# Post-norm block of attention and a four-bit FFN: start, seam and end written out as fixed instruction orders on every engine

**Profile.** One profiled execution on the slowest core, in us unless ns is written; L12 is line 12 of the kernel. 1 busy time (PEld: TensorE's weight loads), 2 busy tenths in 40 slices (PEclk: granted clock), 3 DMA queues, 4 the chain that ended last, 5 costly groups with the idle time before them and its releaser, 6 DMA issues.

```text
span 225.1 us, 3807 instructions
## 1 busy us (share of the span) xinstructions
PE 178.2 (79%) x1019; PEld 122.4 (54%) x1019; DVE 183.7 (82%) x460; ACT 161.4 (72%) x350; POOL 120.8 (54%) x152
## 2 busy tenths in 40 slices
PE   0797799988999995858546799999898989877750
PEld 0133357654656663747323377777676767666640
DVE  0039999999999998983869999999999999999100
ACT  2155869696888876543055578999999999988772
POOL 0004564656527343552031656777878788859941
PEclk9999679999999999785958799999999999999997
DMA  5994000000000000000000000000000000000112
GB/s 178 322 305 118 0 0 4 0 1 3 0 0 0 0 0 1 4 0 0 0 0 0 0 0 6 21 5 24 23 23 23 23 23 23 23 23 25 38 40 55
DMA packets 7332, 7.52 MB, mean 33 GB/s; under 512 B 592, under 2 KB 5904, under 8 KB 7184
## 3 DMA queue, kind: packets, MB, share of 16 engines
q1 hardware_dynamic: 7312, 7.29, 10.7%
HBM read 5.20 MB, written 2.10 MB: 32 GB/s over the span
## 4 chain that ended last, share of the span: by engine, by line
DVE 57%; issue 16%; PE 13%; ACT 7%; DMA 2%; POOL 1%; DVEq 1%; SPq 1%; ACTq 0%; POOLq 0%
DVE cum L798 6%; DVE ps L943 6%; DVE ps L930 5%; DVE a_sb L766 3%; DVE x L817 3%; DVE mid L804 3%; DVE stats L788 2%; DVE x_norm L924 2%; DVE ps L890 2%; DVE ps L945 2%; DVE wr L849 2%; DVE x_sum L934 2%; DVE block_inv L928 2%; PE ps L459 2%; DVE v_sb L856 2%
## 5 line engine op out<-in xcount | busy, mean ns | idle before, releaser
L1074 POOL TENSOR_TENSOR h_round<-h_magic,h_sum 128x704 f32<-128x704 f32 x16 | 26.8, 1677 | 6.9 <-DVE h_sum L912 6.7
L459 PE MATMUL ps<-wdT,hqT 128*128 128x130 f32 (+1 forms) x192 | 27.1, 276 | 2.0 <-ACT hqT L658 2.0
L459 PEld LDWEIGHTS ps<-wdT,hqT 128*128 128x128 f32 (+1 forms) x192 | 25.0, 190 | 5.4 <-ACT hqT L658 2.6
L1052 POOL TENSOR_TENSOR b_q<-x_round,block_scale 128x256 f32<-128x256 f32 x16 | 9.9, 620 | 32.1 <-DVE x_round L937 32.1
L1026 POOL TENSOR_TENSOR u_sb<-wr,grow 128x256 f32<-128x256 f32 x16 | 11.3, 730 | 27.6 <-DVE wr L849 24.7
L486 PE MATMUL ps<-wgT,xqT 128*128 128x352 f32 x64 | 24.4, 508 | 1.4 <-ACT xqT L645 1.4
L490 PE MATMUL ps<-wuT,xqT 128*128 128x352 f32 x64 | 22.6, 478 | 0.7 <-DVE h_sum L912 0.7
L1058 POOL TENSOR_TENSOR b_q<-h_round,block_scale 128x704 f32<-128x704 f32 x16 | 22.2, 1385 | 0.2
L450 PE MATMUL ps<-consts,b_q 128*128 128x128 f32 (+1 forms) x96 | 13.9, 281 | 9.8 <-POOL b_q L1058 8.1
L361 PE MATMUL ps<-xT,wqkv 128*128 128x512 f32 (+1 forms) x16 | 11.5, 811 | 9.4 <-DMA gates<-gate_cols 6.0
L798 DVE TENSOR_TENSOR_SCAN cum<-log_gates 128x128 f32<-128x128 f32 x32 | 17.8, 617 | 0.7 <-ACT log_gates L550 0.4
(11 more groups left out here) (136 smaller groups left out, 518.1 us busy)
## 6 DMA issues: line engine op xcount, KB each, us to landing
out<-y_out SPq DMA_DIRECT2D x16, 128.0 KB, 1.8
xT<-x_by_feature SPq DMA_DIRECT2D x1, 1536.0 KB, 7.9
xT<-x_by_feature SPq DMA_DIRECT2D x2, 256.0 KB, 3.5
wqkv<-w_qkv SPq DMA_DIRECT2D x1, 192.0 KB, 2.4
consts<-const SPq DMA_DIRECT2D x1, 192.0 KB, 4.2
w_raw<-w_down SPq DMA_DIRECT2D x1, 176.0 KB, 3.9
w_raw<-w_gate SPq DMA_DIRECT2D x1, 128.0 KB, 3.3
w_raw<-w_up SPq DMA_DIRECT2D x1, 128.0 KB, 3.2
```

What stands on the lines that cost most here:

```text
L459: pe.matmul(ps_dn[:, t, :], hqT[0:rows, o, t, c, :], wdT[0:rows, c, :], start=(c == 0), stop=False, skip_group_check=True)
L1074: gp.tensor_tensor(h_round[:, :], h_magic[:, :, :].rearrange("p t f -> p (t f)"), h_sum[:, :, :].rearrange("p t f -> p (t f)"), ALU.subtra ...
```

**Starting point.**

| | before |
|---|---|
| median of 3 runs | 225.99 us (224.22 to 226.78) |
| profiled execution, its own time / its span | 226.88 us / 225.1 us |
| mean granted TensorE clock | 0.933 of full speed |
| busy: TensorE / VectorE / ScalarE / GpSimd | 178.2 / 183.7 / 161.4 / 120.8 us |
| chain that ended last, share of VectorE | 57% |
| GpSimd's scaling of a batch (L1058), 128x704, 16 times | 1385 ns each |
| VectorE's normalisation of a batch (L930), 128x704, 16 times | 899 ns each |

**Reference program.**

```python
# x: (16, 256, 128), 2 heads of 64; FFN width 352; quantisation in blocks of 16
q, k, v = heads(Wq), heads(Wk), heads(Wv)
k = k / max(norm(k), 1e-12)
rho = (1 - sigmoid(Wl * k + bl)) * sigmoid(Wg * k + bg)      # decay, per feature
S = rho * S + (1 - rho) * outer(v, k); y = q @ S             # scan over 256 tokens
x = layernorm(x + y @ Wo.T)
def fp4(z):                                                  # per block of 16
    scale = max(max|z| / 6, 1e-12)
    return nearest(|z / scale|, [0, .5, 1, 1.5, 2, 3, 4, 6]) * sign(z) * scale
h = silu(fp4(x) @ fp4(w_gate).T) * (fp4(x) @ fp4(w_up).T)
x = layernorm(x + fp4(h) @ fp4(w_down).T)
```

**Change tried.** The loop over attention steps is unrolled and every stage becomes a function of its own. Start, seam and end are now lists of stage calls, one list per engine. Of the loops, groups 4 to 7 have a new order of stages on every engine with new distances between them, and the FFN loop keeps its order and begins at step 10 in place of step 8 after three unrolled steps. Further:

- two queues issue the first loads, TensorE no longer waits for constants and gate columns before its first projection, and it runs 8 matmuls on a zeroed tile while the loads are under way;
- the FFN's PSUM banks are laid out anew, so that its first pairs can use the banks of the scores, and the first two batches keep their maxima in SBUF;
- the weights are rounded as the activations are: Square on ScalarE to BF16, then two sums on VectorE; their normalisation moves from GpSimd to VectorE;
- the last batch's rounding and scaling run on VectorE, and the judgement of the decay range comes later.

```diff
 @block.sync
   sp.dma_start(wqkv, ...)
-  sp.dma_start(xT[:, 0, :], ...)
   sp.dma_start(consts, ...)
-  sp.dma_start(gates, ...).then_inc(S["loaded_w"], 16)
-  sp.dma_start(xT[:, 1, :], ...)
+  sp.dma_start(gates, ...).then_inc(S["loaded_g"], 16)
   ...
 @block.tensor
-  pe.wait_ge(S["loaded_w"], 32)
-  pe.wait_ge(S["loaded_c"], 16)
+  pe.wait_ge(S["warm"], 1)
+  for _ in range(8):
+      pe.matmul(ps[:, 3, :], warm[:, 0:P], warm[:, :], start=True, stop=True)
+  pe.wait_ge(S["loaded_w"], 16)
   ...
+  k_proj(0, 0); sum_squares(0, 0); v_proj(0, 0); q_proj(0, 0)
+  k_proj(1, 1); scores(0, 0, 1); sum_squares(1, 1); scores(0, 0, 0)
   ...
+  for j in range(4, GROUPS):
+      step(j, j % 2)
+  scores(6, 0, 0); turn_u(5, 1); q_proj(7, 1); v_proj(7, 1); y_sums(5, 1); turn_gate_up()
+  scores(7, 1, 1); o_proj(5, 1); scores(7, 1, 0); turn_u(6, 0); y_sums(6, 0)
+  turn_x(0, 0); turn_down_weight(); gate(0, 0); turn_x(1, 1); up(0, 0); o_proj(6, 0)
+  gate(1, 1); up(1, 1); turn_u(7, 1); y_sums(7, 1); o_proj(7, 1); turn_x(2, 0)
   ...
 @block.scalar
+  act.dma_start(xT[:, 0, :], ...); act.dma_start(w_raw[:, 3:5, :], ...)
+  act.dma_start(w_raw[:, 6:9, :], ...); act.dma_start(xT[:, 1, :], ...)
   ...
+  square_k(0, 0); log_ss(0, 0); root_k(0, 0); exp_lam(0, 0); exp_gam(0, 0)
+  copy_q(0, 0); log_decay(0, 0); square_k(1, 1); square_w()
   ...
 @block.vector
-  v.tensor_scalar(wt.bitcast(I32), w.bitcast(I32), EXP_BITS, None, ALU.bitwise_and)
-  v.tensor_scalar(wc, wt, ROUND_GAIN, ROUND_GAIN, ALU.mult, ALU.max)
+  v.tensor_tensor(blocks(w), blocks(w), over_blocks(w_inv), ALU.mult)         # norm_w
+  v.scalar_tensor_tensor(out=wt, in0=w_step, scalar=STEP_BASE, in1=w, op0=ALU.add, op1=ALU.add)       # sum_w
+  v.scalar_tensor_tensor(out=w, in0=w_step, scalar=STEP_BASE, in1=wt, op0=ALU.add, op1=ALU.subtract)  # round_w
   ...
   def step(j, p):                     # was: each stage under a test of the step number, scan third
+      write(j - 2, p); fall_y(j - 3, o); mask(j - 2, p, 0); mask(j - 1, o, 1)
+      residual(j - 3, o); scan(j - 1, o); tail(j - 1, o); middle(j - 1, o); gaps(j - 1, o)
+      statistics(j - 3, o); norm_k(j, p); aggregate(j - 3, o); norm_x1(j - 4, p)
+      mark(j - 1, o); centre(j - 1, o); copy_v(j, p)
   ...
+  max_w(); norm_k(0, 0); pad_w(); copy_v(0, 0); invert_w(); norm_w(); scan(0, 0)
   ...
+  max_x(0, 0); write(6, 0); pad(0, 0); mask(6, 0, 0); scale(0, 0); invert_x(0, 0)
+  fall_y(5, 1); norm_x(0, 0); max_x(1, 1); scan(7, 1); pad(1, 1); residual(5, 1)
   ...
+  norm_h(15, 1); judge_reach(); sum_h(15, 1); round_h(15, 1); quantise_h(15, 1); tell_far()
 PSUM
-  ps_up = [ps[:, 4:6, 0:FF], ps[:, 2:4, 0:FF]]
-  ps_ht = ps[:, 6:8, 0:3 * P]; ps_xt = ps[:, 6, ...]; ps_dn = ps[:, 7, ...]
+  ps_up = [ps[:, 4:6, 0:FF], ps[:, 6:8, 0:FF]]
+  ps_ht = ps[:, 2:4, 0:3 * P]; ps_dn = ps[:, 3, ...]
+  ps_xt = bank 4 or 6 for pairs 0 and 1, bank 2 for the others
```

More of the change, by code:

```diff
@@ L229, in over_blocks, with x_cols, b_max, b_inv @@
             return scales.unsqueeze(2).to_broadcast([P, n, BLK])
[L231 to L256, removed]
+        def x_cols(g):
+            return xT[:, bass.ds(g, 1), :].rearrange("p g t -> p (g t)")
+        def b_max(b, p):
+            return first_max[:, b] if isinstance(b, int) and b < 2 else ps_max[p]
+        def b_inv(b, p):
+            return first_inv[:, b] if isinstance(b, int) and b < 2 else ps_inv[p]
+        def ffn_steps(eng, step):
+            for j in range(8):
                 step(j, j % 2, j // 2)
@@ L351, in scores @@
                 mm.then_inc(S[("scored0", "scored1")[s]], 1)
[L353 to L419, removed]
@@ new lines, in o_proj, with turn_gate_up @@
+            def o_proj(g, p):
+                if isinstance(g, int) and g == 0:
+                    pe.wait_ge(S["loaded_wo"], 16)
+                after(pe, "y_done", g + 1)
+                for t in range(GT):
+                    mm = pe.matmul(ps_o[:, t * P:(t + 1) * P], yT[:, p, t * P:(t + 1) * P], wo[:, :],
+                                   start=True, stop=True, skip_group_check=True)
+                mm.then_inc(S["o_proj"], 1)
+            def turn_gate_up():
+                pe.wait_ge(S["w_qd"], 1)
+                pe.wait_ge(S["k_normed"], GROUPS)
+                pe.wait_ge(S["q_copied"], GROUPS)
+                for part in range(2):
+                    for c, (_, rows) in enumerate(CH):
+                        mm = pe.transpose(ps[:, part, c * P:c * P + rows], w_q[0:rows, 3 * part + c, :],
+                                          ident[0:rows, 0:rows])
+                mm.then_inc(S["gu_turned"], 1)
@@ L420, in step, with gate @@
+            def gate(g, p):
+                if isinstance(g, int) and g == 0 and not first_run:
+                    pe.wait_ge(S["gu_copied"], 2)
                     pe.wait_ge(S["k_normed"], GROUPS)
                     pe.wait_ge(S["q_copied"], GROUPS)
-                    for part in range(2):
-                        for c, (_, rows) in enumerate(CH):
-                            mm = pe.transpose(ps[:, part, c * P:c * P + rows], w_q[0:rows, 3 * part + c, :],
-                                              ident[0:rows, 0:rows])
@@ new lines, in gate, with up @@
+                after(pe, "siluted", g)
+                for t in range(PT):
+                    mm = pe.matmul(ps_g[:, t, :], xqT[:, p, t, :], wgT[:, :], start=True, stop=True)
+                mm.then_inc(S["gated"], 1)
+            def up(g, p):
+                if isinstance(g, int) and g == 0 and not first_run:
+                    pe.wait_ge(S["gu_copied"], 2)
+                if isinstance(g, int) and g == 1 and not first_run:
+                    pe.wait_ge(S["wd_copied"], 1)
+                if isinstance(g, int):
+                    after(pe, "x_copied", g + 1)
+                after(pe, "h_summed", g - 1)
+                for t in range(PT):
+                    mm = pe.matmul(ps_up[p][:, t, :], xqT[:, p, t, :], wuT[:, :], start=True, stop=True)
+                mm.then_inc(S["upped"], 1)
@@ new lines, in down @@
+            def down(g, p):
+                if isinstance(g, int) and g == 0 and not first_run:
+                    pe.wait_ge(S["wd_copied"], 1)
+                    pe.wait_ge(S["w_mean"], 1)
+                after(pe, "h_copied1", g + 1)
+                after(pe, "h_copied0", g + 1)
+                for t in range(PT):
+                    for c, (at, rows) in enumerate(CH):
+                        pe.matmul(ps_dn[:, t, :], hqT[0:rows, p, t, c, :], wdT[0:rows, c, :],
+                                  start=(c == 0), stop=False, skip_group_check=True)
+                    mm = pe.matmul(ps_dn[:, t, 0:P], ident,
+                                   x1[:, bass.ds(PT * g + t, 1), :].rearrange("p t d -> p (t d)"),
+                                   start=False, stop=True, skip_group_check=True)
+                mm.then_inc(S["down"], 1)
@@ new lines, in count_far, with step @@
+            def count_far():
+                pe.wait_ge(S["judged"], 1)
+                pe.wait_ge(S["siluted"], PAIRS)
+                pe.matmul(ps_g[0:1, 0, 0:1], far[:, :], ones[:, 0:1], start=True, stop=True).then_inc(S["counted"], 1)
+            def step(j, p):
+                o = p ^ 1
+                turn_u(j - 3, o)
+                scores(j - 2, p, 0)
+                q_proj(j - 1, o)
+                v_proj(j - 1, o)
+                y_sums(j - 3, o)
+                k_proj(j, p)
+                scores(j - 1, o, 1)
+                o_proj(j - 3, o)
+                sum_squares(j, p)
@@ new lines, in step2 @@
+                if live2(j, 1):
+                    gate(j - 1, o)
+                    up(j - 1, o)
+            k_proj(0, 0)
+            sum_squares(0, 0)
+            v_proj(0, 0)
+            q_proj(0, 0)
+            k_proj(1, 1)
+            scores(0, 0, 1)
+            sum_squares(1, 1)
+            scores(0, 0, 0)
+            v_proj(1, 1)
+            q_proj(1, 1)
+            k_proj(2, 0)
+            scores(1, 1, 1)
+            sum_squares(2, 0)
+            turn_u(0, 0)
+            scores(1, 1, 0)
@@ new lines, in _ @@
+            turn_u(6, 0)
+            y_sums(6, 0)
+            turn_x(0, 0)
+            turn_down_weight()
+            gate(0, 0)
+            turn_x(1, 1)
+            up(0, 0)
+            o_proj(6, 0)
+            gate(1, 1)
+            up(1, 1)
+            turn_u(7, 1)
+            y_sums(7, 1)
+            o_proj(7, 1)
+            turn_x(2, 0)
+            gate(2, 0)
+            up(2, 0)
+            turn_x(3, 1)
+            gate(3, 1)
+            turn_h0(0, 0)
+            turn_h1(0, 0)
@@ new lines, in _ @@
+            up(3, 1)
+            down(0, 0)
+            turn_x(4, 0)
+            turn_h1(1, 1)
+            gate(4, 0)
+            up(4, 0)
+            turn_h0(1, 1)
+            down(1, 1)
+            turn_x(5, 1)
+            turn_h1(2, 0)
+            turn_h0(2, 0)
+            gate(5, 1)
+            up(5, 1)
+            for j in range(7, 10):
```

(356 more changed lines are left out.)

1031 lines of the change are left out of this document (588 added, 443 removed).

**Effect.** Run time went down by 4.4%.

| | before | after |
|---|---|---|
| median | 225.62 us (224.22 to 226.78, 4 runs) | 215.88 us (215.06 to 216.04, 4 runs) |
| ratio | | 0.956, 95% interval 0.950 to 0.963 |
| profiled execution: time / span | 226.88 / 225.1 us | 215.78 / 213.9 us |
| mean granted TensorE clock | 0.933 | 0.972 |
| busy: TensorE / VectorE / ScalarE / GpSimd | 178.2 / 183.7 / 161.4 / 120.8 us | 170.7 / 182.6 / 161.7 / 112.2 us |

A forecast was written before the change was run, and what follows sets the result against it. The prediction took VectorE to bound the kernel almost everywhere, busy 184 of 225 us, with gains only where it stands still: start 4, seam 5, end 3, together 12 us, giving 214 us, range 208 to 219.

The forecast's parts named there:

- the judgement of the decay range: End: VectorE's 2.1 us of work ahead of a sum the last projection waits for moves behind that sum.
- 4 us at the start: Start: earlier first matmul and shorter line to the first scan, together 5 us, less VectorE's added weight work; counted 4.
- 5 at the seam: Seam, 98 to 118 us: interleaving attention's last groups with FFN work fills most of VectorE's 7.1 idle us; counted 5.
- 3 at the end: End: decay-range work moves behind a sum, VectorE rounds and scales the last batch; the remaining tail stays a chain; counted 3.
- nothing in attention: Steady attention groups: the order changes but VectorE's work stays the same; no gain or loss counted.
- the multiplication of the weights: Start: VectorE takes this from GpSimd, at a cost of about 1.2 us, mostly in idle time.
- The first matmul: Start: loads on two queues and the gate-column wait moved let it begin at 4.5, not 6.00: 1.5 us.
- From the log of the squares to the first scan: Start: other projections and a second square leave this line, which takes some 4 us in place of 7.9.
- its way to the other side: Attention: fixed orders make engines wait, 1.5 us lost in each of eight groups, time 227 us; chance of slower 0.05.
- The rounding and scaling on VectorE: End: the last batch's rounding, 1677 ns on GpSimd, takes about 0.9 us on VectorE; its scaling moves too.

**Why the prediction was near and its reasons were not.**

The forecast was 214 us with a range of 208 to 219; measured were 215.9. The direction was right. That the sum came near, 12 us forecast and 9.7 measured, is in part luck: it was made of 4 us at the start, 5 at the seam, 3 at the end and nothing in attention, and left out both the largest gain and what the new attention order costs.

**The main cause was counted as a cost.** The prediction said that VectorE takes the multiplication of the weights from GpSimd, for about 1.2 us mostly in idle time, and ascribed the start's 4 us to earlier loads and a shorter chain to the first scan. The pass itself took 1.36 us and did lie mostly in idle time; but the move was priced as a cost alone, and this step failed. With the former weight rounding put back alone the new kernel took 222.7 us, so in the new kernel the move is worth 6.8 us, where 9.7 lie between the medians. GpSimd's weight passes of 2.15 to 2.63 us ran beside the first four scans of before and stretched them to 3.08, 3.81, 2.97 and 2.50 us, where a scan alone takes 1.37. Three passes that read, added to the new kernel, cost the same again (222.6 us); three that only write, of the same length, nothing (216.3). The Trainium skill has the mechanism: "SBUF — State Buffer", section "Who interferes with whom", says that a VectorE instruction with two SBUF inputs contends with a GpSimd instruction that reads SBUF, not with one that only writes it. The traces agree, with 3.23 us against 1.36 for one scan. The rows to see it were in the trace of before: the same scan at four different durations. The longer scans are not the whole price: with the former rounding they made up 4.5 of the 6.85 us by which the fifth scan came later, and waits for TensorE, whose granted clock was 0.83 to 0.84 in stretches where the new kernel had 1.00, made up some 1.9; what lowered the clock was not separated. Nor was the move tried in the former order alone.

**The start's own terms.** The first scan starts 4.61 us earlier. The first matmul began 1.31 us earlier (4.73 against 6.04), near the 1.5 of the forecast. From the log of the squares to the first scan 3.9 us were forecast and 1.41 came (7.93 us became 6.52): the fixed order puts a reduction of the weights, which waits until 9.20 us for its load, ahead of the product with the key's root, ready at 9.24, so that product starts at 10.47. The remaining 1.89 us are between the first matmul and that log: the first two products of 512 columns took 2.08 us each before and 1.10 now. The granted-clock row reads 1.00 there in both, so it is their durations that show it. This was in no sum; without the eight warming matmuls they took 2.04 us again and the time was 216.5 us, no loss clear of the scatter: the key's root was ready 1.7 us later, but the product behind it only 0.5 us, as the wait for the weights hides the rest. From the first scan to the fourth VectorE then stands idle 3.4 us in the new order, 0.2 before, and this takes back most of what the shorter scans give there. Read this way, the earlier start and the freed scans together pay for the new order, and neither gain can be read off alone.

**The steady order is not neutral.** The prediction counted nothing for the new order of the attention groups; as its way to the other side it named 1.5 us lost in each group. Undisturbed groups follow each other after 9.4 us before and 10.0 after, so 0.6 us are lost in each. One small operation behind each scan waits for GpSimd's sum of logs: of before the midpoint, 0.97 us, with a mask in front of it that hides a part; after the gap, 1.22 us, with nothing in front. And VectorE's idle time rose from 0.03 to 0.19 us a group. This is read from the traces and was not tried. Before (VectorE's timeline), and after:

```profile
62.57 0.97 DVE L804 TENSOR_SCALAR mid<-cum 128x4 f32<-128x4 f32 x1
```

```profile
56.81 1.22 DVE L1148 TENSOR_TENSOR gap<-gap_tail,cum 128x2 f32<-128x2 f32 x1
```

**The seam** gave 4.1 us in the traces against 5 forecast. The mark in front of it, the last scan, has other calls behind it in the new order, so attention and seam are safer taken together, with 5.55 us. The remaining stop goes with the clock: from 97 to 104 us TensorE was busy 3.9 of 7 us, the granted clock was 0.63 in the next 9 us, and two projections that take 1.35 us each in the FFN loop took 2.71 and 2.55. VectorE waited for them:

```profile
107.64 2.71 PE L453 MATMUL ps<-wgT,xqT 128*128 128x352 f32 x4 [0.46 <-ACT xqT L765]
110.15 2.55 PE L465 MATMUL ps<-wuT,xqT 128*128 128x352 f32 x4
```

```profile
112.80 0.90 DVE L1259 TENSOR_TENSOR ps<-silu,ps 128x704 f32<-128x704 f32 x1 [2.53 <-PE ps L465]
```

With the FFN calls put behind the attention calls the kernel took 230.6 us, 4.6 more than the old one: without the interleaving the other parts of the change do not win.

**The end** was forecast at 3 us and gave 1.2; with the former end put back the kernel took 217.0 us. The rounding and scaling on VectorE take 0.89 and 0.92 us, as forecast. The step that failed is the judgement of the decay range, which was to move out of the way: it moved behind the sum of the batch before the last, but stands ahead of the last one, and lasts 3.05 us where it lasted 2.1 to 2.3, because one of its passes (128x16, 0.20 us before) ends only with GpSimd's scaling beside it:

```profile
198.01 1.20 DVE L1086 TENSOR_TENSOR marks<-spans 128x16 f32<-128x16 f32 x1
197.78 1.39 POOL L1624 TENSOR_TENSOR b_q<-h_round,block_scale 128x704 f32<-128x704 f32 x1
```

The last sum's input was ready at 199.70; it began at 200.50.

Left open: the FFN loop, whose calls are unchanged, lost 0.56 us over eight pairs. And the terms are not additive: the weights' 6.8 us leave about 3 for all orders together, while the stretches of the trace show more, and with the former weights put back the distance to the new kernel grows from 4.0 us at the fourth scan to 6.9 at the fifth: part of the move's relief lies in what the table books as attention.

**What to carry to other kernels.**

When one operation of a kernel takes different times in different places, look first at what the other engines run beside it: on VectorE, a two-input pass from SBUF beside a reading pass of GpSimd is the suspect, and the cure tried here is to take the pass off GpSimd. Side work that "fits into idle time" of an engine is not free if its reads stop another engine: here three such passes, of some two to three microseconds each, together cost 6.7 us. And an operation that is held up shows as a longer busy time, not as idle time before it, so a full engine is worth a look at the durations of its repeated operations.

**What the runs showed of the hardware.**

- VectorE's scan, four tiles of 128x128 float32, took 1.36 us alone and beside two GpSimd memsets of 2.05 us together, and 3.23 us beside a GpSimd addition of 2.16 us: the scan grew by 1.87 us, nearly the whole pass.
- A tiny operation pays the same: 128x2 elements took 1.22 us beside GpSimd's 1.26 us sum of logs, 0.15 elsewhere. Beside the memsets, which only write, a copy of 128x8 elements took 0.82 us in place of 0.17.
- Eight BF16 matmuls of 512 columns on zeros while loads were under way brought the first real products to 1.10 us; without them they took 2.04.
